# What follows the attention of two sublayers, moved into the attention's own block, by tile and batch

### What is the reference?

```python
# layer 1, called with 256 keys and a mask (a1), then with the 512 context rows and none (a2)
def _mha(x, y, ..., causal):
    xn = _ln(x, lnx_g, lnx_b); yn = _ln(y, lny_g, lny_b)
    q, k, v = ...                                  # 16 heads of 32
    a = softmax(q @ k.T * 32 ** -0.5)              # then masked if causal
    o = a @ v                                      # (B, 256, 512)
    x_out = x + o @ li1_w + li1_b                  # projection, residual
    h = gelu(_ln(x_out, ln3_g, ln3_b) @ li2_w + li2_b)
    return x_out + h @ li3_w + li3_b               # perceptron
x = _ln(xx, ln1_g, ln1_b)
x = x + _mha(x, x, a1_..., causal=True)
x = _ln(x, ln2_g, ln2_b)
return x + _mha(x, ee, a2_..., causal=False)

# layer 2: attention over the context, 16 heads of 64, then the feed-forward part's beginning
x = x + tanh(g_xattn[2]) * (softmax(q @ k.T * 64 ** -0.5) @ v @ Wo + bo)
xt = layernorm(x).T
xt = conv1d(xt, conv_w, width 3, padding 1) + conv_b      # along the tokens of one batch
x = xt.T                                                  # then a further attention and experts
```

### Which lines change?

`row_attention` takes a `tail`, an object with one part for each engine, and the blocks behind it go into its own block. At step total + 2 (event P), TensorE projects tiles 0 and 1 (batch 0), and VectorE adds the residual and takes the statistics of those two tiles. When the events are through, the tail normalises batch 0, divides the last chunk by tiles straight from PSUM (its copy E is dropped), projects tiles 2 and 3, and runs perceptron or convolution by batch, with half-width operations and signals in place of block ends. What was one addition over four tiles is done tile by tile (`finish`). In layer 2 the clearing of the padded buffer, the padding on GpSimd and the load of the next weights (`begin(5)`) are in the block as well.

```diff
+        class Tail:
+            def place(self, Wo, groups, outT, bias, dst, gate, src):
+                self.Wo, self.groups, self.outT, self.bias = Wo, groups, outT, bias
+                self.dst, self.gate, self.src = dst, gate, src
+            def project(self, t, bank):
+                for g in range(self.groups):
+                    last = mm(ps[:, bank, 0:P], self.outT(g)[:, tokens(t)], self.Wo[:, g * P:(g + 1) * P], g == 0,
+                              g == self.groups - 1)
+                last.then_inc(*tile_projected.up())
+            def turn(self, pe, h, bank):
+                pe.wait_ge(half_normed.sem, half_normed.at(h + 1))
+                for t in range(2):
+                    last = nc.tensor.transpose(ps[:, bank, tokens(t)], xn[:, 2 * h + t, :], ident)
+                last.then_inc(*half_turned.up())
+            def tensor_early(self, pe, scores, done):
+                pe.wait_ge(reduced.sem, reduced.at(scores))
+                pe.wait_ge(out_done.sem, out_done.at(done))
+                self.project(0, 0)
+                self.project(1, 1)
+            def add(self, dve, t, bank):
+                dve.wait_ge(tile_projected.sem, tile_projected.at(t + 1))
+                residual(dve, ps[:, bank, :], t, self.bias, self.dst, self.gate, self.src).then_inc(*tile_added.up())
+            def spread(self, dve, h):
+                dve.wait_ge(tile_added.sem, tile_added.at(2 * h + 2))
+                for t in (2 * h, 2 * h + 1):
+                    last = nc.vector.bn_stats(stats[:, t, :], self.dst[:, t, :])
+                chain(dve, dve_step, last)
+                for t in (2 * h, 2 * h + 1):
+                    last = nc.vector.bn_aggr(meanvar[:, t, :], stats[:, t, :])
+                chain(dve, dve_step, last)
+                nc.vector.tensor_scalar(rstd[:, 2 * h:2 * h + 2], meanvar[:, 2 * h:2 * h + 2, 1], EPS, None, ADD) \
+                  .then_inc(*half_measured.up())
+            def root(self, act, h):
+                act.wait_ge(half_measured.sem, half_measured.at(h + 1))
+                mine = rstd[:, 2 * h:2 * h + 2]
+                nc.scalar.activation(mine, mine, ACT.Sqrt).then_inc(*half_rooted.up())
+            def normalise(self, dve, h):
+                mine = rstd[:, 2 * h:2 * h + 2]
+                dve.wait_ge(half_rooted.sem, half_rooted.at(h + 1))
+                chain(dve, dve_step, nc.vector.reciprocal(mine, mine))
+                for t in (2 * h, 2 * h + 1):
+                    last = nc.vector.tensor_scalar(xn[:, t, :], self.dst[:, t, :], meanvar[:, t, 0:1], rstd[:, t:t + 1],
+                                                   SUB, MUL)
+                last.then_inc(*half_normed.up())
+            def vector_early(self, dve):
+                for t in (0, 1):
+                    self.add(dve, t, t)
+                self.spread(dve, 0)
...
+        class Perceptron(Tail):
+            def __init__(self, w, pre, src, outT, finish):
+                self.w, self.pre, self.finish = w, pre, finish
+                self.place(w(pre + "li1"), 4, outT, w(pre + "li1_b"), x3, None, src)
...
+            def tensor(self, pe, scores, done):
+                self.turn(pe, 0, 2)
+                pe.wait_ge(half_taken.sem, half_taken.at(1))
+                pe.wait_ge(tile_added.sem, tile_added.at(1))
+                self.hidden(0, (7, 0))
+                pe.wait_ge(probs_ready.sem, probs_ready.at(scores))
+                for t in (2, 3):
+                    pe.wait_ge(out_done.sem, out_done.at(done + t - 2))
+                    self.project(t, t + 1)
+                pe.wait_ge(hidden_taken.sem, hidden_taken.at(4))
+                for t in (0, 1):
+                    pe.wait_ge(tile_added.sem, tile_added.at(t + 3))
+                    self.output(t, t + 3)
+                self.turn(pe, 1, 5)
+                pe.wait_ge(half_taken.sem, half_taken.at(2))
+                self.hidden(1, (1, 2))
+                keep_busy(1, 0)
+                pe.wait_ge(hidden_taken.sem, hidden_taken.at(8))
+                pe.wait_ge(out_done.sem, out_done.at(done + 1))
+                self.output(2, 5)
+                self.output(3, 6)
+            def scalar(self, act):
+                for h in range(2):
+                    self.root(act, h)
+                    banks = ((7, 0), (1, 2))[h]
+                    for f in range(4):
+                        act.wait_ge(hidden_ready.sem, hidden_ready.at(2 * h + f // 2 + 1))
+                        nc.scalar.activation(yT[:, f, h * S:(h + 1) * S], ps[:, banks[f // 2], f % 2 * S:(f % 2 + 1) * S],
+                                             ACT.Gelu, bias=self.w(self.pre + "li2_b")[:, f:f + 1]) \
+                          .then_inc(*hidden_taken.up())
+            def take(self, dve, h, bank):
+                dve.wait_ge(half_turned.sem, half_turned.at(h + 1))
+                nc.vector.tensor_scalar(xnT[:, h * S:(h + 1) * S], ps[:, bank, 0:S], self.w(self.pre + "ln3_g"),
+                                        self.w(self.pre + "ln3_b"), MUL, ADD).then_inc(*half_taken.up())
+            def vector(self, dve, divide):
+                self.normalise(dve, 0)
+                divide(0)
+                self.take(dve, 0, 2)
+                divide(1)
+                for t in (2, 3):
+                    self.add(dve, t, t + 1)
+                self.spread(dve, 1)
+                self.normalise(dve, 1)
+                self.take(dve, 1, 5)
+                for t in range(NT):
+                    dve.wait_ge(output_ready.sem, output_ready.at(t + 1))
+                    chain(dve, dve_step, residual(dve, ps[:, t + 3, :], t, self.w(self.pre + "li3_b"), x3, None))
+                    self.finish(dve, t)
+        xpad = yT[:, 2:4, 0:S + 2]
+        class Convolution(Tail):
+            def __init__(self, w, outT, w2, pad, load):
+                self.w2, self.pad, self.load = w2, pad, load
+                self.place(w("Wo"), 8, outT, w("bo"), x, gate(2, 0), None)
...
+            def tensor(self, pe, scores, done):
+                self.turn(pe, 0, 2)
+                pe.wait_ge(probs_ready.sem, probs_ready.at(scores))
+                for t in (2, 3):
+                    pe.wait_ge(out_done.sem, out_done.at(done + t - 2))
+                    self.project(t, t + 1)
+                pe.wait_ge(loaded[1].sem, loaded[1].at(0))
+                pe.wait_ge(tile_added.sem, tile_added.at(2))
+                self.conv(pe, 0, 0)
+                keep_busy(1, 7)
+                self.turn_rows(pe, 0, 2)
+                self.turn(pe, 1, 5)
+                keep_busy(1, 7)
+                self.conv(pe, 1, 1)
+                keep_busy(2, 7)
+                self.turn_rows(pe, 1, 6)
+            def scalar(self, act):
+                for h in range(2):
+                    self.root(act, h)
+                    act.wait_ge(half_turned.sem, half_turned.at(h + 1))
+                    act.wait_ge(cleared.sem, cleared.at(1))
+                    nc.scalar.copy(xpad[:, h, 1:S + 1], ps[:, 2 + 3 * h, 0:S]).then_inc(*half_taken.up())
+                    act.wait_ge(conv_ready.sem, conv_ready.at(h + 1))
+                    nc.scalar.activation(ynT[:, h * S:(h + 1) * S], ps[:, h, 0:S], ACT.Identity, bias=self.w2("conv_b")) \
+                      .then_inc(*conv_taken.up())
+                    act.wait_ge(conv_turned.sem, conv_turned.at(h + 1))
+                    nc.scalar.copy(x2[:, 2 * h:2 * h + 2, :].rearrange("p t c -> p (t c)"), ps[:, (2, 6)[h], 0:S]) \
+                      .then_inc(*conv_rows_taken.up())
+            def vector(self, dve, divide):
+                self.normalise(dve, 0)
+                divide(0)
+                divide(1)
+                for t in (2, 3):
+                    self.add(dve, t, t + 1)
+                self.spread(dve, 1)
+                self.normalise(dve, 1)
...
+            def gpsimd(self, pool, scores, values):
+                pool.wait_ge(probs_used.sem, probs_used.at(values // B))
+                nc.gpsimd.memset(xpad[:, :, :], 0.0).then_inc(*cleared.up())
+                pool.wait_ge(probs_ready.sem, probs_ready.at(scores))
+                self.pad(pool)
...
+
+        def row_attention(D, Lk, qT, kT, value, outT, fold, later_only=False, tail=None):
...
+                if s == total + 2 and tail:
+                    events.append(("P", 0))
...
-                                keep_busy(2, 0)
+                                keep_busy(2, 2)
...
+                        elif kind == "P":
+                            tail.tensor_early(pe, total, len(chunks) // B)
+                    if tail:
+                        tail.tensor(pe, total, len(chunks))
                 @block.gpsimd
                 def _(pool):
...
+                    if tail:
+                        tail.gpsimd(pool, total, len(chunks))
+                if tail:
+                    @block.sync
+                    def _(sp):
+                        tail.sync(sp)
                 @block.scalar
```

(139 more changed lines are left out.)

### What does the profiler show before the change?

The page is one execution under the profiler, slowest core; times in us unless marked ns, Lnnn a source line. Parts: engine busy times, 40 slices in busy tenths (PEclk is TensorE's granted clock), DMA queues, the critical chain, the costliest instruction groups (busy, mean ns, idle before and its releaser), DMA issues. The chain is left out here.

```text
span 973.5 us, 16042 instructions
## 1 busy us (share of the span) xinstructions
PE 827.1 (85%) x6050; PEld 484.9 (50%) x6056; DVE 554.4 (57%) x1283; ACT 426.3 (44%) x650; POOL 207.3 (21%) x268
## 2 busy tenths in 40 slices
PE   5897994857986799968898999998697996798898
PEld 2452442333654366543355466665343674243576
DVE  4695875754784578546323767673384224584412
ACT  4352783432553165425422544442365432377342
POOL 6300000000760099600000165654000400000000
PEclk9998996878999899999999999999998998999899
DMA  5750004023000000005005000000240310600000
GB/s 161 189 99 1 1 1 163 1 79 137 1 2 0 1 2 2 2 1 132 1 1 209 1 2 1 2 1 1 84 94 2 60 41 0 242 2 1 1 1 11
DMA packets 10524, 42.20 MB, mean 43 GB/s; under 512 B 2128, under 2 KB 6160, under 8 KB 9104
## 3 DMA queue, kind: packets, MB, share of 16 engines
q1 hardware_dynamic: 10144, 39.99, 13.8%
q10 hardware_dynamic: 304, 1.18, 0.4%
HBM read 36.97 MB, written 4.19 MB: 42 GB/s over the span
## 5 line engine op out<-in xcount | busy, mean ns | idle before, releaser
L295 PE MATMUL ps<-arena 32*128 32x256 f32 (+4 forms) x1472 | 243.2, 395 | 5.6 <-PEq L105 3.2
L295 PEld LDWEIGHTS ps<-arena 32*128 32x128 f32 (+2 forms) x1472 | 155.6, 159 | 52.5 <-DVE negmax L704 18.7
L704 DVE TENSOR_REDUCE negmax<-ps 128x1 f32<-128x512 f32 (+1 forms) x192 | 124.5, 685 | 37.9 <-PE ps L295 36.0
L987 DVE TENSOR_REDUCE row_max<-ps 128x1 f32<-128x512 f32 (+1 forms) x160 | 105.4, 686 | 48.7 <-PE ps L295 48.1
L295 PE MATMUL ps<-onesb 128*128 128x512 bf16 x226 | 78.4, 461 | 56.6 <-PEq L105 50.6
L969 ACT ACTIVATE probs<-ps 128x512 f32<-128x512 f32 x140 | 79.7, 597 | 97.9 <-PE ps L295 97.8
L687 ACT ACTIVATE probs<-ps 128x1024 f32<-128x1024 f32 x96 | 97.5, 1019 | 39.0 <-PE ps L295 38.4
L295 PE MATMUL ps<-xnT,weights_odd 128*128 128x512 f32 x160 | 73.7, 593 | 2.5 <-PEq L105 1.7
L1718 ACT ACTIVATE probs<-ps,weights_odd 128x512 f32<-128x512 f32 x64 | 44.0, 687 | 58.7 <-PE ps L295 58.6
L295 PEld LDWEIGHTS ps<-onesb 128*128 128x128 bf16 x226 | 22.2, 110 | 93.2 <-issue 72.3
L1003 DVE RECIPROCAL out_sb<-out_sb 128x256 f32<-128x256 f32 x32 | 55.9, 1746 | 21.8 <-ACT out_sb L975 21.8
(11 more groups left out here) (269 smaller groups left out, 1211.6 us busy)
## 6 DMA issues: line engine op xcount, KB each, us to landing
weights_odd<-in_w_L1f SPq DMA_DIRECT2D x1, 5120.0 KB, 15.4
weights_odd<-in_w_L2f SPq DMA_DIRECT2D x1, 4954.0 KB, 14.8
weights_odd<-in_w_L3f SPq DMA_DIRECT2D x1, 4180.0 KB, 13.9
weights_even<-in_w_L1x SPq DMA_DIRECT2D x1, 3594.0 KB, 12.2
arena<-q_scratch SPq DMA_DIRECT2D x24, 96.0 KB
arena<-context_q_scratch SPq DMA_DIRECT2D x24, 96.0 KB
context_k_scratch<-yT SPq DMA_DIRECT2D x4, 384.0 KB, 3.6
weights_even<-in_w_L2x SPq DMA_DIRECT2D x1, 1056.0 KB, 8.1
```

Of the source, the lines that this page charges most:

```text
L295: return nc.tensor.matmul(out, lhsT, rhs, start=start, stop=stop, skip_group_check=skip)
L704: nc.vector.tensor_reduce(negmax[:, chunk % 2, t, j:j + per_bank], ps[:, n % 2, :].rearrange("p (a k) -> p a k", k=Lk), AX, MAX, negate=Tr ...
L987: nc.vector.tensor_reduce(into, scores, AX, MAX, negate=True).then_inc(*reduced.up())
```

### How fast was the old version?

| | |
|---|---|
| time, median of three | 975.92 us |
| profiled execution, its own time | 975.28 us |
| its span | 973.5 us |
| PE busy (TensorE matmul) | 827.1 us, 85% |
| PEld busy (weight load) | 484.9 us, 50% |
| DVE busy (VectorE) | 554.4 us, 57% |
| ACT busy (ScalarE) | 426.3 us, 44% |
| POOL busy (GpSimd) | 207.3 us, 21% |
| mean granted clock of TensorE | 0.949 of full speed |

### What was predicted before the run?

Behind each attention, serial engine work in blocks was taken to bound the time, not throughput. Tails falling from 74.3 to 47.5 us save 26.8, less 7.6 for the early projection: net 19.2, giving 956.7, stated as 956.5 us (949 to 963).

### What happened to the run time?

The edit saved 1.2% of the run time.

The changed kernel takes 962.14 us (median of four, 960.78 to 965.18) beside 975.88 us; the ratio is 0.9875 with an interval of 0.9849 to 0.9902. In a later set of runs the same kernel took 957.62 us (957.11 to 963.67) beside 974.77 us, a ratio of 0.9828 (0.9785 to 0.9872). In the first set the quotient of the two medians is 0.9859; it lies inside the interval of the ratio, but is not the same number.

The account below looks back on a forecast made before the run.

Parts of the forecast that it names:

- the price of the early projection: Attention's last steps, where TensorE sets the pace: half projections cost 1.9 us twice in layer 1, 3.8 in layer 2; 7.6 together.
- little else could come back: Outside the changed stretches: parts are serial in either form, later blocks find the same data at the same relative time; no size.
- nothing in the stage was bound by throughput: Behind each attention, engines work one after another in blocks all must leave; 74.3 us in all, all on the path.
- The three tails at 17, 16 and 14.5 us: What stays behind the masked, context and layer 2 attentions: half-width steps without block ends, 47.5 us; 26.8 us go.
- Batch 0's normalisation, said to be done when the last sum ends: Behind each attention: batch 0's projection, residual, statistics and normalisation are done when the last sum over keys ends.
- The rival: Early projection waits for VectorE, batch chain runs at lower clock: tails 25 us each plus 7.6, near 984 us; slower 0.02.

### What the prediction had right, and which steps failed

The prediction was 956.5 us (949 to 963), from a sum that gave a gain of 19.2 us. The first set of runs had 962.14 us, a gain of 13.7 us by the medians; its ratio, times 975.9, is 963.7 us, just outside the range. The second set gained 17.2 us (957.62 beside 974.77). The direction and the mechanism were right. Two steps failed: the price of the early projection, put at 7.6 us and measured as 10.6, and the claim that little else could come back, where 4.2 us came back in the profiled execution of the first set.

Two words are used below. The drain is the stretch of an attention's last steps in which the projection of batch 0 now stands; the tail is what follows the attention's last sum over keys.

**The main cause.** Batch 0's projection, residual and statistics are done under the attention's last steps, so that its normalisation, hidden layer or convolution can start about when the last sum over keys ends, and fill the time in which batch 1's last heads are divided and projected. With this early part put behind the last sum and all else kept, the kernel took 968.8 us in place of 957.6: 11.2 of the 17.2 us hang on it. The other 6.0 us were not taken apart. 14 blocks added to the kernel before showed 0.35 us for a block end, so the 14 ends that are gone would be 4.9 us of them, an estimate; what the halves gain by running beside each other, and the clock, are in the rest.

**That nothing in the stage was bound by throughput, and that 74.3 us of it lay on the path:** right. All engines are as busy as before, and the stage still shrank.

**The three tails at 17, 16 and 14.5 us, 47.5 in all:** 18.2, 16.5 and 13.2 us, 47.9 in all. Removing 26.8 us was forecast and 26.4 came. The first tail is long for a reason that the sum left out: TensorE's granted clock is 0.91 there and 1.0 in the second, and its hidden layer and projection take 2.75 and 2.89 us where the second's take 2.00 and 1.95. With the early projection moved by one step, that tail had a clock of 1.00 and took 16.8 us. Batch 0's normalisation, said to be done when the last sum ends, was so only behind the context attention; the other two tails waited 1.0 and 0.3 us for it. The clock has a share in the gain too, which the sum did not name. Before the change the projection of all four tiles stood behind an idle time of 3.2 us of TensorE and began at the lower level:

```profile
293.26 5.44 PE L295 MATMUL ps<-weights_even,y 128*128 128x128 f32 x32 [3.19 <-PEq L105]
```

It took 5.44 and 5.15 us in layer 1, beside 3.81 for as many products at full clock; the halves that are left for the tail take 1.95 us where the clock is full.

**That the early projection costs 7.6 us in the drain:** this term was mis-sized; it measured 10.6 us (2.9, 2.9 and 4.7). The projections' own 1.9, 1.9 and 3.8 us were priced rightly: issued one or two steps later, they cost 7.3 us in all. The other 3 us come from their place. They stood between two score steps on 32 or 64 rows each, in different row groups, which before ran side by side, the second 0.23 us behind the first; a matmul on all 128 rows between them ends that, and costs 0.9 us more each time than its own length. The Trainium skill, "TensorE: Matmul & The Clock Gate", in its part on packing small matmuls, says that matmuls in different row groups run concurrently; by that, full-height work between two of them costs their overlap too, and the trace agrees: in layer 2 two steps take 1.4 us together, and each of them 1.2 us alone.

**That little else can return, and that later blocks keep their relative time:** this step failed in the first set. In its profiled execution 4.2 us came back behind the changed part, in instructions that the change does not touch: TensorE stayed at 1.2 GHz from about 883 past 900 us, behind a stretch (880 to 884 us) in which it was busy 1.70 of 4 us, and at the gate and the experts' first matmuls the lead shrank. The same kernel in its next profile was back at 2.4 GHz before 892 us, and took 279.5 us from behind the convolution to the end, beside 280.0 before the change. The experts' first 16 matmuls took 9.74 us in that one execution and 7.11 in all seven others that were profiled, four of them with the old and three with the changed code ahead of them. So this loss is the clock's scatter. The first set's other runs have no trace, but their mean granted clock was as low (0.943 to 0.950, beside 0.957 to 0.958 in the three runs of the second set near 957 us, and 0.949 in its run of 963.67 us). That the second set ended within 1.1 us of the forecast is in part luck: with the drains at their measured price the sum gives a gain of 16.2 us, 959.7 us.

**The rival (tails as long as before, drains on top, 984 us):** its conditions did not come about. The projection waits for nobody in the drain. ScalarE loads four tables around each perceptron tail, 1283 ns apiece, and in the tail behind the context attention it does so while it would wait:

```profile
417.51 1.28 ACT L805 ACT_TABLE_LOAD   x1
420.10 0.20 ACT L805 ACTIVATE rstd<-rstd 128x2 f32<-128x2 f32 x1 [1.30 <-DVE rstd L799]
```

These rows are the root for batch 1's norm: the load of its table ends at 418.79 us and its input is ready at 420.07. The Trainium skill, "ScalarE activation tables: per-element evaluation and per-set limits", in its section "What a function is on this engine", gives 1283 ns for a change between sets; the trace has the same. Nearest to the rival was the kernel with the early part put back behind the sum: TensorE waited 2.8 us for the normalised rows in each tail, behind each of these waits its clock fell to half for 3 to 7 us, and of the 26.4 us only 6.3 were left.

Moving the projection is no gain in itself. Alone, with the blocks kept, it made the kernel slower by 0.21%, with an interval of 0.04 to 0.38% (978.3 us beside 975.7): it takes 6.0 us out of the tails and puts 10.6 us into the drains.

### What carries over to other kernels?

Work pulled ahead into a stage whose pace TensorE sets is paid in full there, so it pays only if it opens a chain that can then run beside waits; here moving the projection alone cost 0.2%, and with residual and statistics beside it, ahead of a chain by batch, the early place was worth 11.2 us. Place it in TensorE's order where full-height matmuls stand anyway, not between two small ones that share the array. Count block ends at their measured price, and when a time differs by a few us between sets of runs, compare the granted clock of untouched stretches before looking for a cause in the change.

### What was unexpected of the hardware?

- The same program, on the same instructions, left the lower clock level before 892 us in one execution and after 900 us in another. The spans of the two profiles were 960.9 and 955.5 us, and 4.4 of the 5.4 us lay in the instructions that the slower one ran between 880 and 905 us.
- The kernels' common part ahead of the masked attention's first score step by key, the same instructions in all eight profiles, ended anywhere from 240.8 to 245.5 us.
- An idle time of 2.8 us of TensorE in a tail was followed by half the clock for the hidden layer and the projection behind it (3.78 and 3.21 us for what takes 2.00 and 1.95), so that the wait cost 3 us more than itself.
- A block end cost the same 0.35 us in 12 of 13 of the blocks put in a row (0.55 in the other), even with one engine at work in the block.
